# ScalarE normalises both entries' heads ahead of the copies of v, VectorE takes two of these copies, and GpSimd's scatters change places with its powers

**Profile.** How to read it: one execution, slowest core, us unless ns; L and a number is a source line. 1 busy time by engine, 2 the same in 40 slices (tenths; PEclk the granted TensorE clock), 3 DMA queues, 4 the chain that set the end, 5 groups by cost and what they waited for, 6 DMA issues and landing times.

```text
span 319.6 us, 7287 instructions
## 1 busy us (share of the span) xinstructions
PE 267.1 (84%) x2347; PEld 247.4 (77%) x2347; DVE 217.3 (68%) x761; ACT 174.4 (55%) x402; POOL 173.3 (54%) x200
## 2 busy tenths in 40 slices
PE   0899979998998999899989989997808326999991
PEld 0769868987997998799879879996808226999990
DVE  3499837766965776596577758654725544999991
ACT  3841794668349456935863694567075012666640
POOL 3067608653982787197368809845283620454462
PEclk9999999999999999999999999999957855999997
DMA  7999999999100001000000000100000004333310
GB/s 234 352 412 382 436 392 384 385 386 376 56 34 2 0 2 36 0 0 34 0 0 0 34 0 2 36 2 2 0 34 0 34 35 104 89 104 97 91 48 2
DMA packets 19212, 36.90 MB, mean 115 GB/s; under 512 B 2273, under 2 KB 8548, under 8 KB 18800
## 3 DMA queue, kind: packets, MB, share of 16 engines
q1 hardware_dynamic: 17680, 33.33, 29.6%
q0 software_dynamic: 1504, 3.22, 3.0%
HBM read 15.08 MB, written 21.92 MB: 116 GB/s over the span
## 4 chain that ended last, share of the span: by engine, by line
PE 51%; ACT 15%; issue 11%; POOL 10%; DVE 8%; DMA 3%; SPq 1%; POOLq 0%; ACTq 0%; DVEq 0%
PE bankU L690 9%; ACT z L449 8%; POOL out L421 7%; PE bankA L671 7%; PE bankU L626 5%; PE bankU L685 5%; ACT qkT L486 3%; PE bankA L566 2%; PE bankB L699 2%; POOL small L315 2%; PE bankC L699 2%; PE bankC L566 2%; PE bankA L567 2%; PE bankA L568 2%; PE bankC L568 2%
## 5 line engine op out<-in xcount | busy, mean ns | idle before, releaser
L331 POOL TENSOR_TENSOR yT<-yT,sg 128x512 f32<-128x512 f32 x30 | 37.9, 1285 | 57.3 <-ACT yT L466 57.3
L449 ACT ACTIVATE z<-bankU,small 128x128 f32<-128x128 f32 x128 | 46.9, 505 | 23.1 <-POOL small L320 23.1
L315 POOL TENSOR_TENSOR small<-small,half_row 128x8 f32<-128x8 f32 (+3 forms) x34 | 41.1, 1208 | 27.2 <-DVE small L900 10.2
L421 POOL DMA_INDIRECT out<-sg,w_raw x23 | 22.3, 970 | 31.2 <-DVE sg L1095 30.9
L897 DVE BATCH_NORM_STATS2 st_u<-bankU 128x6 f32<-128x128 f32 x128 | 26.9, 281 | 15.0 <-PE bankU L690 15.0
L466 ACT ACTIVATE yT<-bankU,gn 128x256 f32<-128x256 f32 x64 | 30.1, 573 | 6.2 <-PE bankU L626 6.2
L690 PE MATMUL bankU<-v_sb,prob 128*128 128x128 f32 x256 | 32.6, 281 | 0.0
L690 PEld LDWEIGHTS bankU<-v_sb,prob 128*128 128x128 f32 x256 | 29.9, 192 | 1.8
L548 ACT ACTIVATE qkT<-w 128x512 f32 x23 | 14.5, 629 | 25.5 <-PE bankU L822 13.8
L1083 DVE TENSOR_SCALAR sg<-bankU,b_cur 128x128 f32<-128x128 f32 x92 | 25.9, 344 | 2.7 <-PE bankU L822 1.7
L626 PE MATMUL bankU<-cst,z 128*128 128x128 f32 x128 | 17.4, 295 | 11.6 <-ACT z L449 11.6
(11 more groups left out here) (204 smaller groups left out, 721.7 us busy)
## 6 DMA issues: line engine op xcount, KB each, us to landing
bucket<-fill SPq DMA_DIRECT2D x8, 2112.0 KB, 20.9
w<-in_w SPq DMA_DIRECT2D x2, 2048.0 KB, 21.4
w_raw<-bucket SPq DMA_DIRECT2D x23, 132.0 KB, 2.1
w_raw<-in_wqkvg SPq DMA_DIRECT2D x3, 512.0 KB, 4.9
cst<-in_constants SPq DMA_DIRECT2D x1, 1536.0 KB, 9.5
bucket<-fill SPq DMA_DIRECT2D x1, 924.0 KB, 20.6
x_all<-in_x SPq DMA_DIRECT2D x2, 384.0 KB, 7.9
cst<-in_constants SPq DMA_DIRECT2D x1, 768.0 KB, 6.3
```

Of the source, the lines that this page charges most:

```text
L315: return pool.tensor_tensor(out_ap, in_ap, half_row[:, 0:in_ap.shape[1]], ALU.pow)
L331: pool.tensor_tensor(y, y, sg[:, ds(n % 2, 1), 2 * j:2 * j + 2, :].rearrange("p a h n -> p (a h n)"), ALU.mult).then_inc(y_done, 1)
L421: pool.indirect_dma_start(out=out.rearrange("b t d -> (b t) d"), in_=eout[:, k % RING, :], in_offset=None, out_offset=bass.IndirectOffsetO ...
L449: a = act.activation(z[:, b, h * V:(h + 1) * V], bankU[b][h % 2][:, (h // 2) * V:(h // 2 + 1) * V], ACT.Identity, scale=rs_u[:, b, h:h + 1 ...
```

**Starting point.**

| | us |
|---|---|
| median of 3 runs (lowest, highest) | 322.0 (319.83, 322.12) |
| profiled execution | 321.37 |
| its span | 319.6 |
| busy PE / DVE / ACT / POOL | 267.1 / 217.3 / 174.4 / 173.3 |
| a middle step, from one turn of z to the next (160.95 to 189.53) | 28.58 |

**Task.**

```python
# x: (2, 1024, 128); 8 heads, q and k of 64, v of 128; 8 experts
x = x + retention(layernorm(x))     # scores = rotary(q) rotary(k)^T * decay, causal; o = scores v
                                    # o = layernorm of each head of o, * gn_weight + gn_bias, * silu(g); o Wo^T
x = x + moe(layernorm(x))           # logits = x centroids^T; the best expert alone:
                                    # layernorm, * ln_g + ln_b, relu(. W1 + b1) W2 + b2, + its input
```

**Patch.** ScalarE normalises entry 1 directly behind entry 0, ahead of the copies of v; before, it did so at the end of the step. Of the four copies of v, ScalarE keeps two; VectorE takes the other two, behind its z2. The semaphore of the copies is split in two. GpSimd's scatters move ahead of the first power, with the wait for their rows ahead of the last gate; in the last attention step they move behind the second power, with the wait for their rows between the powers.

```diff
@@ gpsimd step
                 if prev:
                     gate(n - 1, 2)
-                    if cur:
-                        gate(n - 1, 3)
-                if prev2:
+                if prev2 and (next1 or not cur):
                     rows_ready(n - 2)
+                if prev and cur:
+                    gate(n - 1, 3)
+                if prev2 and (next1 or not cur):
+                    to_bucket()
                 if cur:
                     rstd_heads(n, 0)
-                if prev2:
+                    if prev2 and not next1:
+                        rows_ready(n - 2)
+                    rstd_heads(n, 1)
+                if prev2 and cur and not next1:
                     to_bucket()
-                if cur:
-                    rstd_heads(n, 1)
@@ scalar
-            def copy_v(n):
-                for i in range(4):
-                    act.wait_ge(v_mm, 4 * n + i + 1)
-                    act.activation(v_sb[:, i // 2, 512 * (i % 2):512 * (i % 2) + 512], ring[i][:, :], ACT.Copy).then_inc(v_done, 1)
+            def copy_v(n, i, done):
+
+                act.wait_ge(v_mm, 4 * n + i + 1)
+                act.activation(v_sb[:, i // 2, 512 * (i % 2):512 * (i % 2) + 512], ring[i][:, :], ACT.Copy).then_inc(done, 1)
@@ scalar step
                 if cur:
                     normalise_heads(n, 0)
+                    normalise_heads(n, 1)
                 if next1:
-                    copy_v(n + 1)
+                    copy_v(n + 1, 2, v_high_done)
+                    copy_v(n + 1, 3, v_high_done)
...
-                if cur:
-                    normalise_heads(n, 1)
@@ scalar, before the steps
-            copy_v(0)
+            for i in range(4):
+                copy_v(0, i, v_low_done if i < 2 else v_high_done)
@@ tensor turn_qk
-                    pe.wait_ge(v_done, 4 * n + i + 1)
+                    pe.wait_ge(v_low_done if i < 2 else v_high_done, 2 * n + i % 2 + 1)
@@ vector
+            def copy_v(n, i):
+
+                eng.wait_ge(v_mm, 4 * n + i + 1)
+                eng.tensor_copy(v_sb[:, 0, 512 * i:512 * i + 512], ring[i][:, :]).then_inc(v_low_done, 1)
@@ vector step
                     ins.then_inc(z2_done, 1)
                     eng.wait_ge(z2_done, n)
+                if next1:
+                    copy_v(n + 1, 0)
+                    copy_v(n + 1, 1)
+                if prev:
                     if prev2:
```

More of the change, by code:

```diff
@@ L214, in preln_retention_moe_kernel @@
         qk_mm, rot_mul, rot_add = sem("qk_mm"), sem("rot_mul"), sem("rot_add")
-        v_mm, v_done = sem("v_mm"), sem("v_done")
+        v_mm, v_low_done, v_high_done = sem("v_mm"), sem("v_low_done"), sem("v_high_done")
         qkT_mm, qkT_done = sem("qkT_mm"), sem("qkT_done")
```

**Estimate beforehand.** The prediction took ScalarE's queue at the end of each 28.6 us middle step to set the pace: 322.0 - 8.4 (seven steps) - 3.2 (last attention step) = 310.4; it predicted 311.0 us, range 307.5 to 316.0 us.

**Effect.** Change in run time: +3.6%.

| | before | after |
|---|---|---|
| median of 4 runs, us (lowest, highest) | 321.6 (319.83, 322.12) | 333.29 (331.27, 334.7) |
| span of the profiled execution, us | 319.6 | 331.5 |
| busy PE / DVE / ACT / POOL, us | 267.1 / 217.3 / 174.4 / 173.3 | 280.1 / 230.9 / 167.4 / 173.7 |

The ratio is 1.0364, with a 95% interval of 1.0333 to 1.0395: the kernel became 3.6% slower. Lines of kernel.py have moved by a few; L452 is now ScalarE's normalisation, L484 its copy of v, L630 the turn of z.

What follows compares the result with a forecast made beforehand.

Steps and rivals of the forecast that it cites:

- the turn of z follows the scores at once: In a middle step, TensorE no longer stands idle 1.53 us between the scores and the turn of z.
- the tail: End of a middle step, ScalarE's queue through entry 1's normalisations; claimed to set the pace and lose those 2.96 us.
- 0.35 us for copies that end later: Middle step: scatters delay powers and normalisations, so ScalarE's copies of v end at 184.5 instead of 184.1; costs about 0.35 us.
- the step gains 1.2 us, 8.4 us in seven steps: Middle steps: 1.53 us of TensorE idle time saved less about 0.35, near 1.2 us each, 8.4 us over seven.
- The sum: Whole kernel: 322.0 less 8.4 for seven steps, less 3.2 for the last attention step, giving 310.4 us.
- seven steps gain: Each of seven steps gains near 1.2 us, 8.4 us together; the first steps were called less sure.
- the last attention step gives 3.2 us: Last attention step: first power need not wait, second precedes scatters, normalisation begins earlier; about 3.2 us reach the end.
- The strongest way to the other side: GpSimd held 2.5 us longer by scatters; seven steps lose 1.3 us each, near 328 us; slower by over 1%: chance 0.03.

**Why the prediction was wrong.**

The main cause: the change moves the turn of z about 1.6 us ahead, GpSimd's gates move with it, and they then run while VectorE chooses each token's expert. Two of VectorE's instructions stand still for a gate each, 1.27 and 1.22 us instead of 0.17; TensorE idles 1.98 us behind them, and its granted clock then falls from 1.00 to 0.50 for 3.4 us. Five middle steps take about 30.8 us instead of 28.6. With nothing but the choice moved to a place where GpSimd is idle, the changed kernel took 311.6 us instead of 333.3; with GpSimd's first gate held until the choice is over, 317.4 us; with only entry 1's normalisation put back at the end of ScalarE's step, 317.5 us. The choice moved in the kernel before changed nothing (321.5 us).

Point by point:

- Forecast: the turn of z follows the scores at once, and the tail loses TensorE's 1.53 us of idle time, less 0.35 us for copies that end later, 1.2 us a step. The mechanism was right, the size a little low: from the projection of g to the next turn of z the step lost 1.60 us, and with the choice moved the whole step did. The 0.35 us were not seen.
- Forecast: so the step gains 1.2 us, 8.4 us in seven steps. This is the step that failed: it let the saving of the tail through as the saving of the step. The stretch behind the turn of z was carried over unchanged, because TensorE runs there without a break. But the turn of z also releases ScalarE's weighting and with it GpSimd's gates, and in the profile before the first gate began at 162.89, only 0.54 us behind the end of the choice at 162.35. The sum had no term for what the gates would meet when they came 1.6 us earlier. It was +2.14 us of stall and +1.69 us behind it a step, of these 1.58 us of low clock.
- The price of such a meeting stood in the trace before. While the gates of 170.34 to 172.86 ran, two small instructions of VectorE on the heads' statistics took 0.77 and 1.31 us, where a step's second pair took 0.17 and 0.16. They stood on no path that set the end, and were passed over. The timeline of the kernel before:

```profile
170.89 0.77 DVE L865 TENSOR_TENSOR small<-st_u 128x8 f32<-128x8 f32 x1
171.58 1.31 DVE L866 TENSOR_TENSOR small<-st_u 128x8 f32<-128x8 f32 x1
...
176.77 0.17 DVE L865 TENSOR_TENSOR small<-st_u 128x8 f32<-128x8 f32 x1
176.87 0.16 DVE L866 TENSOR_TENSOR small<-st_u 128x8 f32<-128x8 f32 x1
```

- Forecast: seven steps gain. Even without the collision it is six, and one against them. In step 0 nothing of an earlier chunk keeps TensorE busy, so the copies of v did not wait for TensorE but stood behind entry 1's normalisation, and the first turn of z came at 48.98 us instead of 46.95; with only that normalisation put back it came at 45.74. In the changed kernel with the choice moved, the first turn of z came 2.29 us late, and each of the six steps from there to the seventh turn gained about 1.6 us, 9.55 in all. The balance, 7.26 us, is near the 8.4 us of the sum by luck: a gain counted too low and a step counted the wrong way offset each other. The timeline of the kernel before, then of the kernel after:

```profile
37.05 2.90 ACT L449 ACTIVATE z<-bankU,small 128x128 f32<-128x128 f32 x8 [2.09 <-POOL small L320]
39.80 0.63 ACT L481 ACTIVATE v_sb<-bankA 128x512 f32<-128x512 f32 x1
```

```profile
36.89 2.90 ACT L452 ACTIVATE z<-bankU,small 128x128 f32<-128x128 f32 x8 [2.09 <-POOL small L320]
39.99 2.90 ACT L452 ACTIVATE z<-bankU,small 128x128 f32<-128x128 f32 x8 [0.20 <-POOL small L320]
42.75 0.64 ACT L484 ACTIVATE v_sb<-bankB 128x512 f32<-128x512 f32 x1
```

- Forecast: the last attention step gives 3.2 us. From its turn of z to the next it gave 1.70 us (21.83 to 20.13), 2.97 us with the choice moved, and 2.96 us with only entry 1's normalisation put back: the term was right, and the collision, which in that step held four instructions for 1.0 to 1.2 us each, took the difference.
- The strongest way to the other side, by the forecast: the scatters hold GpSimd 2.5 us longer, 328 us. The kernel did end on that side, but not by that way. With the scatters in their new place and only entry 1's normalisation put back, it took 317.5 us, 1.1% less than before; the scatters took 1.06 and 0.97 us, against 1.07 and 0.97 before.

What stays open: whether an order with entry 1's normalisation last in step 0 alone would keep the rest of the gain (no run has it); and, where TensorE's idle stretch was filled with 1.4 us of further products and the kernel took 323.4 us, why about 2 us more than the five steps account for were gained outside them.

**What to carry to other kernels.**

When a change lets an engine start earlier, follow what it releases, engine by engine, and lay the new times over what the others do then: a gap of 0.54 us between two engines' work was all the room that this kernel had, and the change asked for 1.6. Small instructions that take eight times as long as their twins in the same trace are a price list for such overlaps, even where they cost nothing yet. A stall ahead of TensorE can cost more than its length, once the clock falls behind it: here 2.14 us of stall brought another 1.6 us of slow matmuls.

**What the runs showed of the hardware that was not expected.**

- A VectorE instruction of 16 elements per partition took 1.27 us instead of 0.17 while GpSimd multiplied 512 elements per partition, and GpSimd was not slowed (a pair of gates 2.54 us, 2.55 before). Only some kinds stood still: the comparisons and products that read two tensors in SBUF did; a reduction, with one tensor in SBUF (0.17 us), and the rotary products, which read one tensor in PSUM (0.68 us), did not, both while GpSimd added rotary halves. The timeline of the kernel after, in the step of the stall:

```profile
178.70 1.27 POOL L325 TENSOR_TENSOR rot_q<-rot_q,rot_sin 128x512 f32<-128x512 f32 x1
178.95 0.68 DVE L895 TENSOR_TENSOR rot_sin<-bankC,cst 128x512 f32<-128x512 f32 x1
179.74 0.17 DVE L938 TENSOR_REDUCE to_row<-route 128x2 uint32<-128x16 f32 x1
```

The Trainium skill, page "SBUF — State Buffer", section "Who interferes with whom", has this as a rule: a VectorE instruction with two inputs in SBUF contends with a GpSimd instruction that reads SBUF, and one with at most one such input, outside some modes of its own, does not. The traces here agree, with 1.27 us against 0.17 on one side and 0.17 and 0.68 us on the other.

- TensorE's granted clock fell to 0.50 (1.2 GHz) for 3.4 us, from 1.6 us after TensorE had taken up work again behind 1.98 us of idle time. In the other four steps it fell too, behind 1.61 to 2.01 us. Behind 0.59 us of idle time at the same place it stayed at 1.00 (2.4 GHz), and so it did behind the 1.53 us ahead of the turn of z in the kernel before.
